# A gated cross-attention and expert layer: sixteen heads of a batch attended in one run of 32 products, and the order of every engine's work changed around it

**Profile.** The page is one execution under the profiler, slowest core; times in us unless marked ns, Lnnn a source line. Parts: engine busy times, 40 slices in busy tenths (PEclk is TensorE's granted clock), DMA queues, the critical chain, the costliest instruction groups (busy, mean ns, idle before and its releaser), DMA issues.

```text
span 1074.3 us, 27962 instructions
## 1 busy us (share of the span) xinstructions
PE 1008.8 (94%) x10466; PEld 896.4 (83%) x10466; DVE 731.9 (68%) x1442; ACT 563.7 (52%) x1002; POOL 574.2 (53%) x591
## 2 busy tenths in 40 slices
PE   5789999999999999999999999999999999999976
PEld 3468888898888889888888888888888888889866
DVE  3687776677777667777766767776676777666632
ACT  2155655555565555555555555555565555556443
POOL 5365545556554555655455565555656455565522
PEclk9689999999999999999999999999999999999998
DMA  6411111101111110111111111211112111000000
GB/s 181 152 36 36 56 55 41 55 26 54 44 54 54 39 48 31 54 44 54 52 40 41 37 54 44 54 50 42 34 44 54 44 55 46 30 26 21 11 20 10
DMA packets 54672, 51.65 MB, mean 48 GB/s; under 512 B 4962, under 2 KB 54242, under 8 KB 54626
## 3 DMA queue, kind: packets, MB, share of 16 engines
q1 hardware_dynamic: 53762, 51.01, 15.4%
q10 hardware_dynamic: 864, 0.00, 0.0%
HBM read 42.56 MB, written 8.44 MB: 47 GB/s over the span
## 4 chain that ended last, share of the span: by engine, by line
PE 83%; DVE 7%; ACT 5%; issue 2%; SPq 1%; DMA 1%; POOL 0%; DVEq 0%; POOLq 0%; ACTq 0%
PE y L1192 17%; PE i L1168 17%; PE s L1096 10%; PE i L1019 4%; PE s L1080 4%; PE i L1009 4%; PE i L1180 4%; PE y L1009 4%; PE y L1019 3%; PE y L1028 3%; PE y L1144 3%; PE o L1109 3%; PE s L1073 3%; PE o L1118 3%; DVE XT_lo L753 2%
## 5 line engine op out<-in xcount | busy, mean ns | idle before, releaser
L439 POOL TENSOR_TENSOR T<-T,top 128x512 f32<-128x512 f32 x256 | 265.3, 1047 | 175.0 <-DVE top L737 175.0
L446 POOL TENSOR_TENSOR H_lo<-hf,H_hi 128x512 fp32r<-128x512 f32 x128 | 165.2, 1290 | 142.5 <-ACT H_hi L599 142.5
L728 DVE SCALAR_TENSOR_TENSOR T<-s,rstd,bias 128x512 f32<-128x512 f32 x256 | 187.1, 742 | 3.8 <-PE s L1080 2.0
L737 DVE TENSOR_REDUCE top<-T 128x4 f32<-128x512 f32 x256 | 171.1, 680 | 3.1
L545 ACT ACTIVATE PT<-s 128x512 f32<-128x512 f32 x256 | 149.4, 598 | 25.3 <-PE s L1096 25.3
L1096 PE MATMUL s<-ident,T 128*128 128x128 f32 x1024 | 153.1, 278 | 4.4 <-POOL T L439 4.4
L808 DVE SCALAR_TENSOR_TENSOR hf<-r,val,i 128x512 f32<-128x512 f32 x128 | 95.4, 745 | 89.0 <-ACT i L590 89.0
L1192 PE MATMUL y<-wf_hi,H_lo 128*128 128x256 f32 x512 | 152.5, 298 | 1.8 <-POOL H_lo L446 1.5
L1168 PE MATMUL i<-XT_lo,wi_hi 128*128 128x256 f32 x512 | 146.3, 286 | 0.3
L1168 PE MATMUL i<-XT_hi,wi_hi 128*128 128x256 f32 x512 | 143.6, 280 | 0.0
L1168 PE MATMUL i<-XT_hi,wi_lo 128*128 128x256 f32 x512 | 143.5, 280 | 0.0
(11 more groups left out here) (149 smaller groups left out, 2359.9 us busy)
## 6 DMA issues: line engine op xcount, KB each, us to landing
CT<-ctx_t SPq DMA_DIRECT2D x32, 256.0 KB, 2.8
XL<-x_t SPq DMA_DIRECT2D x32, 256.0 KB, 2.7
XS<-x SPq DMA_DIRECT2D x32, 256.0 KB, 3.0
X<-x SPq DMA_DIRECT2D x32, 256.0 KB, 3.5
out<-X SPq DMA_DIRECT2D x32, 256.0 KB, 2.2
MB<-mask_scratch SPq DMA_DIRECT2D x32, 128.0 KB, 2.9
wi_raw<-wi_t SPq DMA_DIRECT2D x1, 1024.0 KB, 5.4
bias<-bias_scratch SPq DMA_DIRECT2D x4, 256.0 KB, 4.2
```

Of the source, the lines that this page charges most:

```text
L439: nc.gpsimd.tensor_tensor(T[:, b, j, :, :], T[:, b, j, :, :], top[:, b, j, :].unsqueeze(2).broadcast_to([P, 4, SEQ]), ALU.subtract).then_i ...
L446: nc.gpsimd.tensor_tensor(HS[1][:, 2 * n:2 * n + 2, :], hf[:, n % 2, :].rearrange("p (f t) -> p f t", f=2), HS[0][:, 2 * n:2 * n + 2, :].b ...
L728: nc.vector.scalar_tensor_tensor(out=T[:, b, j, :, :].rearrange("p i k -> p (i k)"), in0=s_bank[j][:, :], scalar=rstd1[:, par, b:b + 1], i ...
L737: nc.vector.tensor_reduce(top[:, b, j, :], T[:, b, j, :, :], AX_X, ALU.max).then_inc(top_done, 1)
```

**Timings so far.**

| what | before |
|---|---|
| median of 3 runs | 1074.01 us (1073.41 to 1080.53) |
| profiled execution: its own time, its span | 1075.99 us, 1074.3 us |
| TensorE busy | 1008.8 us (94%) |
| VectorE, GpSimd, ScalarE busy | 731.9 (68%), 574.2 (53%), 563.7 us (52%) |
| granted TensorE clock, 0 to 75 us and from 100 to 1040 us | 0.83, 1.00 |
| the values' first product in two successive steps | at 521.47 and 552.92 us |
| all waits of TensorE listed from 200 to 1000 us | 8.2 + 7.3 + 3.3 + 0.2 us |
| mean of one: exponential on ScalarE, add of the bias on VectorE, subtraction on GpSimd | 598, 742, 1047 ns |
| one product of 128x256 after another in a run | 0.12 us |

**Task.**

```python
# x, ctx: (64, 128, 256); H = 16 heads of 16; mask: (64, 1, 1, 128)
x = x + tanh(g_xattn) * xattn(src=ctx, dst=layernorm(x), mask)
x = x + tanh(g_ffn)   * ffn(layernorm(x))

def xattn(src, dst, mask):
    q, k, v = dst @ Wq.T, src @ Wk.T, src @ Wv.T          # split in 16 heads
    scores = einsum('bqhd,bkhd->bhqk', q, k) + rel_bias[:, bucket(k - q)]
    attn = softmax(where(mask, scores, -1e9))
    return einsum('bhqk,bkhd->bqhd', attn, v) @ Wo.T

def ffn(h):                                               # two experts e, d_ff = 1024
    return sum(val[e] * relu(h @ wi.T + h @ A[e].T @ Bm[e].T) @ wo.T for e in top_k)
```

**Change tried.** The sixteen heads of a batch are attended in one call of 32 instructions, after all four exponentials, where before each bank of four heads had a call of its own, eight instructions, spread over the step. The semaphore of this product counts once a batch instead of four times, so the exponential of the next batch waits for the whole of the last attend. The written order of TensorE, ScalarE, VectorE, GpSimd and of the transfers is new. Queries now open a step and values follow the attention's output; the keys of the next group and three transposes stand together. In the start, the large load `wi_raw` is issued later, the values' weights are split before the first expert's fold, and the fold uses banks o and y for both halves.

```diff
-            def attend(group, b, j):
+            def attend(group, b):
                 g, par, half = group
-                pe.wait_ge(exp_done, 8 * g + 4 * b + j + 1)
-                if j == 0: ...
+                pe.wait_ge(exp_done, 8 * g + 4 * b + 4)
...
+                for j in range(NBANK):
+                    for i in range(4):
+                        head = 8 * (i // 2) + 2 * j + i % 2
+                        last = nc.tensor.matmul(o_bank[32 * i:32 * i + 32, j * SEQ:(j + 1) * SEQ],
+                                                V[:, par, b, head, :], PT[:, j, i * SEQ:(i + 1) * SEQ],
+                                                start=True, stop=True)
                 last.then_inc(av_done, 1)
```

The other engines around the places that the prediction names:

```diff
 # ScalarE: exponentials, the parts of keys and queries
-                if from_group(k, 4):
-                    act.wait_ge(av_done, k - 3)
+                if from_group(2 * g + b, 1):
+                    act.wait_ge(av_done, 2 * g + b)
...
+                    exps(near[-1], 1, 0)
+                    attended(near[-1], 0)
+                    exps(near[-1], 1, 1)
+                    queries_high(near[0])
+                    exps(near[-1], 1, 2)
+                    exps(near[-1], 1, 3)
+                    attention_high(near[-2])
+                    hidden_input_high(near[-2])
 # VectorE, end of a step
+                    second_residual(near[-2])
+                    keys_low(near[1], 0)
+                    queries_low(near[1])
+                    keys_low(near[1], 1)
+                    normalise(near[0], 0)
+                    attention_low(near[-1])
 # VectorE, start of a step
+                    add_bias(near[0], 0, 0)
+                    add_bias(near[0], 0, 1)
+                    first_residual(near[-2])
+                    row_maxima(near[0], 0, 0)
+                    add_bias(near[0], 0, 2)
+                    row_maxima(near[0], 0, 1)
+                    hidden_input_low(near[-2])
```

More of the change, by code:

```diff
@@ L37, in neighbours @@
     near = {}
-    for d in range(-3, 4):
+    for d in range(-3, 5):
         at = first + d
@@ L369, in step @@
                     near = {d: Group(sp.snap(n.g), n.par, n.half) for d, n in near.items()}
+                if near[3] and from_group(near[3].g, 2):
+                    load_queries(near[3])
                 if near[2] and from_group(near[2].g, 2):
[L371 to L382, removed]
+                    load_mask_of(near[2])
+                if near[-2]:
+                    store(near[-2])
+                if near[4] and from_group(near[4].g, 2):
+                    load_context(near[4])
+                    load_statistics(near[4])
+                if near[0] and from_group(near[0].g, 2):
+                    load_residual(near[0])
+            for early in range(-2, LOOP_FROM):
                 step(0, early)
@@ L386, in _ @@
                 step(i, LOOP_FROM + 1)
-            for late in range(LOOP_FROM + 2 * LOOPS, NG + 3):
+            for late in range(LOOP_FROM + 2 * LOOPS, NG + 2):
                 step(0, late)
@@ L463, in step @@
                 near = neighbours(i, first)
-                if near[0]:
-                    query_input_low(near[0])
-                if isinstance(i, int) and first == 0:
-                    expert_step_weights()
[L468 to L481, removed]
+                if near[-2]:
+                    hidden_low(near[-2], 0)
+                    hidden_low(near[-2], 1)
+                if near[1]:
+                    query_input_low(near[1])
+                if near[0]:
+                    lower(near[0], 1, 0)
+                if near[-2]:
+                    hidden_low(near[-2], 2)
+                    hidden_low(near[-2], 3)
+                if near[1]:
+                    first_deviation(near[1])
+                if isinstance(i, int) and first == -1:
+                    expert_step_weights()
+                if near[-2]:
+                    second_deviation(near[-2])
                 if near[0]:
-                    first_deviation(near[0])
+                    lower(near[0], 1, 1)
+                    lower(near[0], 1, 2)
+                    lower(near[0], 1, 3)
                 if near[1]:
[L485 to L489, removed]
+                    lower(near[1], 0, 0)
+                    lower(near[1], 0, 1)
+                if near[2]:
+                    context_low(near[2])
+                if near[1]:
+                    lower(near[1], 0, 2)
+                    lower(near[1], 0, 3)
             for early in range(-2, LOOP_FROM):
@@ L618, in step @@
                 near = neighbours(i, first)
[L619 to L652, removed]
                 if near[-1]:
                     exps(near[-1], 0, 2)
[L655 to L658, removed]
                 if near[0]:
@@ L662, in step @@
                     exps(near[-1], 0, 3)
+                if isinstance(i, int) and first == 1:
+                    hidden_weights_high(1)
                 if near[0]:
                     keys_high(near[0], 1)
-                    queries_high(near[0])
-                if isinstance(i, int) and first == 1:
-                    hidden_weights_high(1)
                 if near[-1]:
@@ L671, in step @@
                     exps(near[-1], 1, 1)
+                if near[0]:
+                    queries_high(near[0])
+                if near[-1]:
+                    exps(near[-1], 1, 2)
+                    exps(near[-1], 1, 3)
                 if near[-2]:
                     attention_high(near[-2])
+                    hidden_input_high(near[-2])
+                if near[1]:
+                    context_high(near[1])
+                    query_input_high(near[1])
+                if near[-2]:
+                    inner_high(near[-2])
+                if near[-1]:
+                    attended(near[-1], 1)
+                if near[0]:
+                    exps(near[0], 0, 0)
+                if isinstance(i, int) and first == 0:
+                    hidden_weights_high(0)
+                if isinstance(i, int) and first == 1:
+                    ffn_weights_high(0)
+                if near[-2]:
+                    relu_first(near[-2], 0)
+                    relu_first(near[-2], 1)
+                    relu_second(near[-2], 0)
+                    relu_second(near[-2], 1)
+                    hidden_high(near[-2], 0)
+                    hidden_high(near[-2], 1)
+                    relu_first(near[-2], 2)
+                    relu_first(near[-2], 3)
+                    relu_second(near[-2], 2)
+                    relu_second(near[-2], 3)
+                    hidden_high(near[-2], 2)
+                    hidden_high(near[-2], 3)
+                if near[0]:
+                    exps(near[0], 0, 1)
+                if isinstance(i, int) and first == 0:
+                    output_weights_high()
+                if isinstance(i, int) and first == 1:
+                    ffn_weights_high(1)
             act.wait_ge(setup_k, 16)
@@ L681, in _ @@
             for early in range(-2, LOOP_FROM):
-                if early == 1:
+                if early == 0:
                     act.wait_ge(setup_v, 16)
@@ L866, in first_expert @@
                 dve.wait_ge(w0_psum, 2 * f + 2)
-                for c, bank_ in ((0, (o_bank, y_bank)[f]), (1, (i_bank[1], i_bank[0])[f])):
+                for c, bank_ in ((0, o_bank), (1, y_bank)):
                     nc.vector.tensor_tensor(wi_raw[:, c, half_f], wi_raw[:, c, half_f], bank_[:, :], ALU.add
@@ L882, in split_lora, with first_expert_start @@
                 last.then_inc(lora_split, 1)
+            def first_expert_start():
+                dve.wait_ge(step_split, 4)
+                first_expert(0)
             def output_weights_low():
@@ L921, in step @@
[L921 to L947, removed]
@@ L948, in step @@
-                if near[-1]:
-                    add_bias(near[-1], 1, 3)
-                    row_maxima(near[-1], 1, 1)
-                    row_maxima(near[-1], 1, 2)
-                if near[-3]:
-                    second_residual(near[-3])
-                if near[-1]:
-                    row_maxima(near[-1], 1, 3)
-                if isinstance(i, int) and first == 1:
-                    output_weights_low()
-                if isinstance(i, int) and first == 2:
-                    ffn_weights_low(1)
@@ L960, in step @@
-                if near[0]:
-                    keys_low(near[0], 0)
-                    queries_low(near[0])
-                if isinstance(i, int) and first == 1:
-                    hidden_weights_low(1)
-                if near[0]:
-                    keys_low(near[0], 1)
-                if near[-2]:
-                    attention_low(near[-2])
-                if near[-1]:
-                    normalise(near[-1], 0)
-                if near[1]:
-                    first_statistics(near[1])
+                if near[0]:
+                    add_bias(near[0], 0, 0)
+                    add_bias(near[0], 0, 1)
```

(210 more changed lines are left out.)

33 lines of the change are left out of this document (9 added, 24 removed).

**Effect.** The edit saved 4.7% of the run time.

The kernel after takes 1024.44 us (median; 1022.56 to 1028.31) against 1074.54 us before: a ratio of 0.9528, with a 95% interval of 0.9497 to 0.9559. It is 50 us faster, and the range given, 1036 to 1070 us, was too high.

A forecast was written before the change was run, and what follows sets the result against it. The prediction took TensorE to bound every step and summed 1074 - 38 (between products) + 19 (net saving of 0.6 us a step, as written) - 4 (start) = 1051 us, between 1036 and 1070.

The forecast's parts named there:

- the new waits: TensorE's waits in a step under the new order: 1.0 us added, XT_lo's 0.3 us staying, residual and ON's 0.4 us going.
- 1.0 us for the low parts of queries, keys and attention output: Transposed attention output, first scores and attention output each wait for a low part: 1.0 us a step together.
- 0.3 us for XT_lo: TensorE's existing wait for the low part of the transposed layer sum, 0.3 us, was to stay.
- The waits for the residual and for the divided attention output (ON): Existing TensorE waits in a step, 0.4 us, which should go with the new order.
- the price of a run within full-size products: An attend run among full-size products costs TensorE 0.35 us beyond its products; two runs a step of five save about 1.0 us.
- the time between products: TensorE's changes between kinds of product: fewer attend runs and transpose clusters save 1.2 us a step, 38 us over 32 steps.
- The 0.2 us for the transposes: Transposes stand in six clusters instead of eight, saving some 0.2 us a step.
- the start: Before the steps, the values' weights no longer wait 4.6 us behind the first fold; 4 us counted as saved.
- The way to the other side: Exponentials wait for the whole previous attend, delaying the queries' high part; 2 us of waits a step would give 1083 us.

**Why the prediction was wrong.**

**The main cause.** TensorE sets the time of a step, and the new kernel takes it in and out of the 32-column attend products two times a step instead of five, in an order where this uncovers no wait. With one of the two merged runs split in four again and all else of the new order kept, the kernel took 1064.5 us instead of 1024.4: 1.36 us more a step, of which 1.0 us is three times in and out (0.33 us each) and 0.3 us a wait for the residual that the long run had covered. That is 40 of the 50 us. That same kernel, the new order with five runs a step, is about 9 us faster than the kernel before; which parts of the order bring the 9 us was not taken apart. The merge and the order don't add up: the merge made alone, in the old order, took 1092.7 us, 19 us more than before.

**Wrong: the new waits.** This is the step that failed. The prediction let the listed waits grow from 0.75 to about 1.35 us a step: 1.0 us for the low parts of queries, keys and attention output, and 0.3 us for XT_lo (the low part of the transposed layer sum), which it said would stay. They fell to 0.40 us. That is 0.95 us a step too much, 30 us of 32 steps. The 1.0 us was given as one sum; its parts and the other waits came out as follows:

- The transposed attention output waits 0.19 us for the low part of the queries. The prediction had a ScalarE and a VectorE operation ahead of it, 1.4 us, perhaps an exponential, and 1.3 us of transposes as cover. The rows of the kernel after, ScalarE, VectorE and TensorE:

```profile
524.94 0.28 PE L1016 MATMUL y<-XQ_hi,wq_hi 128*128 128x256 f32 x1
525.06 1.03 PE L1105 MATMUL s<-ident,T 128*128 128x128 f32 x8
525.26 0.60 ACT L538 ACTIVATE Q_hi<-y 128x512 fp32r<-128x512 f32 x1 [0.39 <-PE y L1016]
...
525.89 0.69 DVE L754 SCALAR_TENSOR_TENSOR Q_lo<-Q_hi,y 128x512 fp32r<-128x512 f32 x1 [2.10 <-ACT Q_hi L538]
525.93 0.60 PE L1127 MATMUL o<-ident,OE 128*128 128x128 f32 x4
526.49 0.74 DVE L772 SCALAR_TENSOR_TENSOR K_lo<-i,parity,K_hi 128x512 fp32r<-128x512 f32 x1
526.72 0.63 PE L1035 MATMUL y<-ident,ON 128*128 128x128 f32 x4 [0.19 <-DVE Q_lo L754]
527.37 0.51 PE L1082 MATMUL s<-MB,ones_row 1*128 1x512 f32 x4
```

  The two operations take 1.3 us (525.26 to 526.58), and ScalarE had been idle for 0.39 us when the queries came, so no exponential stood in the way.
- The first scores show no listed wait for the keys' low part: it ends at 527.23 us, and the scores start at 527.37, behind transposes that started at 526.72. The VectorE operation that the prediction counted here runs beside these transposes. What may be left is about 0.1 us, too short for the list (an estimate: the four transposes take 0.65 us up to the next start, where four of them ahead of scores took 0.53 in the kernel before).
- The attention output waits 0.21 us for its own low part.
- XT_lo: no listed wait in the steady steps, against 0.3 forecast. Between the transposes of the layer's sum and the first products of the expert part stand 32 attends, 1.01 us, where there were sixteen, 0.57 us, with four transposes behind them in both kernels. The prediction counted the merged run only as a saving and not as a longer cover. With the 32 attends put ahead of the transposes of the layer's sum, the wait came back with 1.04 us a time and the kernel took 1057.5 us.
- The waits for the residual and for the divided attention output (ON), 0.4 us, went as forecast. The residual is covered by the value products; with them put back ahead of the scores its wait was 0.82 us and the kernel took 1057.5 us.

**Right: the price of a run within full-size products.** The prediction said that an attend run costs 0.35 us beyond its work there. With three more runs among the expert's products the kernel paid 0.33 us for each. The Trainium skill, page "TensorEngine Tiling (Array Packing)", section "Key Properties", says that changing the tiling mode, not just the tile, drains TensorE. The trace agrees with a cost of such a change, 0.33 to 0.35 us for in and out together; that it is a drain is not shown by any run here.

**Right in size, partly by luck: the time between products.** Three fewer runs were to save 1.0 us a step and fewer clusters of transposes 0.2 us, 1.2 us in all, and the time between products outside listed waits fell by 1.22 us, 39 us over 32 steps against 38 forecast. Added up from the starts in one step of each kernel (an estimate), the three runs are about 0.95 us of it. The 0.2 us for the transposes rested on no row, and the trace of the kernel before has nothing of the kind:

```profile
484.96 0.28 PE L1009 MATMUL i<-CTX_hi,wk_hi 128*128 128x256 f32 x1
485.08 0.60 PE L1096 MATMUL s<-ident,T 128*128 128x128 f32 x4
485.44 0.36 PE L1009 MATMUL y<-XQ_lo,wq_hi 128*128 128x256 f32 x1
485.64 0.28 PE L1009 MATMUL y<-XQ_hi,wq_lo 128*128 128x256 f32 x1
```

From 484.96 to 485.64 lie 0.68 us: two products at 0.12 us and four transposes at 0.11 us, the pace at which eight of them follow each other (525.06 to 525.93). A cluster of transposes costs nothing of its own here. What stands in its place, about 0.3 us, is for the most part the share of waits that the list leaves out. With the wait for XT_lo, listed at 0.33 us, 0.43 us went: the first product of the expert part starts 0.98 us behind the start of the four transposes ahead of it in the kernel before (527.90 to 528.88), and 0.55 us in the kernel after (503.52 to 504.07). And one of the five old runs, the eight attends ahead of the product that waits for the relu, had cost nothing in its place: that product started 0.96 us behind the last one of the expert's first layer with it and, in the kernel with the merge alone, without it.

**Wrong: the start.** The prediction counted 4 us for it, since the values' weights would no longer wait 4.6 us behind the fold of the first expert. That wait went, and another came: the low part of the first keys now stands in VectorE's order behind statistics that wait 7.24 us for a load, and TensorE waits 8.6 us for it; by the third step the gain was 0.3 us.

With these two terms put right the sum is 1051 - 30 + 4 = 1025 us, and 1024.4 was measured. So close a sum is in part luck too, as the 38 us between products was.

**The way to the other side** that the prediction named, 2 us of waits a step behind exponentials that wait for the whole attend, and 1083 us, did not come: ScalarE waits for the attend run (2.36 us ahead of the next exponential in one step) and still has the queries' high part in time. The merge alone, in the old order, has 2.0 us of listed waits a step and 1092.7 us, but for other work: the residual, the relu and the low part of the hidden values. That the 2 us agree is chance; that a merge in the wrong order can cost more than it saves is what that run shows.

**What to carry to other kernels.**

On an engine that is busy all the time, look for changes of product shape that cost time of their own, and read each from the starts in the timeline, since no list of waits shows it. Here going in and out of the 32-column products cost 0.33 us, and a cluster of transposes nothing. A short run of products put between two others may be there to cover a wait: before gathering such runs, list for each place which operation of another engine runs beside it, and lay the order anew so that the long run stands behind the product whose result takes longest to come back. When estimating waits in a new order, follow one step through all engines with start times, since a part that seems late may arrive while other products still run.

**What the runs showed that was not expected.**

- Fewer changes of shape made the kernel slower when the order was kept otherwise: 1092.7 us against 1073.7, with about 0.6 us a step saved between products and 1.26 us of idle time added.
- One swap of two neighbouring calls on one engine, with no other line changed, is worth 33 us (1057.5 against 1024.4), as the wait comes back in every step (26 times between 200 and 1000 us).
- Eight attends more in a run take 0.21 to 0.22 us: runs of 8, 16 and 32 take 0.36, 0.57 and 1.01 us.
- A short run can be free where it stands: the eight attends ahead of the product that waits for the relu took 0.36 us, and without them that product started no earlier (0.96 us behind the last product of the expert's first layer in both kernels).
